# A recurrence on TensorE: groups of products that begin on the tile held from the group before

**Profile.** The page is one execution under the profiler, slowest core; times in us unless marked ns, Lnnn a source line. Parts: engine busy times, 40 slices in busy tenths (PEclk is TensorE's granted clock), DMA queues, the critical chain, the costliest instruction groups (busy, mean ns, idle before and its releaser), DMA issues.

```text
span 758.2 us, 45932 instructions
## 1 busy us (share of the span) xinstructions
PE 692.1 (91%) x18809; PEld 624.9 (82%) x18809; DVE 283.1 (37%) x1548; ACT 501.0 (66%) x5151; POOL 6.2 (1%) x18
## 2 busy tenths in 40 slices
PE   6999999999999999999999999999999999999997
PEld 5888888888888888888888888888888888888886
DVE  6533333333333333333333333333333333333332
ACT  6766666666666666666666666666666666666665
POOL 3000000000000000000000000000000000000000
DMA  8000000000000000000000000000000000000000
GB/s 286 7 11 8 8 11 11 9 11 8 8 11 11 9 11 7 9 11 11 10 11 8 8 11 11 9 11 6 10 11 9 11 11 6 10 11 9 8 7 6
DMA packets 12261, 12.35 MB, mean 16 GB/s; under 512 B 1802, under 2 KB 11029, under 8 KB 12057
## 3 DMA queue, kind: packets, MB, share of 16 engines
q1 hardware_dynamic: 11979, 9.46, 4.1%
q0 software_dynamic: 64, 0.00, 0.0%
q10 hardware_dynamic: 14, 0.00, 0.0%
HBM read 7.36 MB, written 2.10 MB: 12 GB/s over the span
## 4 chain that ended last, share of the span: by engine, by line
PE 76%; ACT 19%; issue 2%; DMA 1%; SPq 1%; DVE 1%
PE acc L358 49%; ACT h_pre L554 19%; PE pre L358 15%; PE pre L331 4%; PE p_w L315 4%; PE p_w L303 2%; PE p_w L298 1%; DMA w_f<-w_dram 1%; PE pre L328 1%; SPq L230 0%; DVE w_s L824 0%; ACT w_s L614 0%; ACT lay_s L568 0%; PE pre L473 0%; SPq L240 0%
## 5 line engine op out<-in xcount | busy, mean ns | idle before, releaser
L358 PE MATMUL acc<-h_pre,wh_s 128*128 128x2 f16 x8184 | 379.5, 167 | 56.9 <-ACT h_pre L554 0.3
L554 ACT ACTIVATE h_pre<-pre 128x2 f16<-128x2 f32 x2046 | 240.7, 169 | 247.0 <-PE pre L358 245.0
L358 PEld LDWEIGHTS acc<-h_pre,wh_s 128*128 128x128 f16 x8184 | 296.3, 105 | 121.0 <-ACT h_pre L554 104.3
L724 DVE TENSOR_TENSOR h_lo<-p_f,h_pre 128x4 f16<-128x4 f32 x1024 | 166.3, 162 | 461.2 <-ACT p_f L560 456.4
L358 PE MATMUL pre<-h_rnd,wh_s 128*128 128x2 f16 x4088 | 274.0, 171 | 0.0
L358 PE MATMUL acc<-h_lo,wh_s 128*128 128x2 f16 x4092 | 257.3, 167 | 0.0
L358 PEld LDWEIGHTS pre<-h_rnd,wh_s 128*128 128x128 f16 x4088 | 191.5, 109 | 0.0
L358 PEld LDWEIGHTS acc<-h_lo,wh_s 128*128 128x128 f16 x4092 | 188.9, 106 | 0.1
L564 ACT ACTIVATE h_f<-acc 128x4 f32<-128x4 f32 x1023 | 185.3, 181 | 0.5 <-PE acc L358 0.5
L562 ACT ACTIVATE h_rnd<-acc 128x4 f16<-128x4 f32 x1021 | 172.6, 169 | 0.0
L560 ACT ACTIVATE p_f<-acc 128x4 f32<-128x4 f32 x1022 | 161.5, 158 | 0.0
(11 more groups left out here) (120 smaller groups left out, 154.6 us busy)
## 6 DMA issues: line engine op xcount, KB each, us to landing
w_f<-w_dram SPq DMA_DIRECT2D x8, 512.0 KB, 8.3
x_in<-x_dram SPq DMA_DIRECT2D x32, 64.0 KB, 2.3
out_dram<-o_row SPq DMA_DIRECT2D x63, 32.0 KB, 1.9
w_f<-w_dram SPq DMA_DIRECT2D x1, 256.0 KB, 4.8
base_f<-base_dram SPq DMA_DIRECT2D x1, 256.0 KB, 10.7
wh_f<-wh_dram SPq DMA_DIRECT2D x1, 256.0 KB, 10.8
wx_f<-wx_dram SPq DMA_DIRECT2D x1, 256.0 KB, 10.7
out_dram<-o_row SPq DMA_DIRECT2D x1, 30.0 KB, 2.2
```

Source lines behind the costliest of these rows:

```text
L358: return nc.tensor.matmul(dst, wh_s[:, pw, ki, mo * P:(mo + 1) * P], h[:, par, ki, :], start=False, stop=True, skip_group_check=True)
L554: nc.scalar.activation(h_pre[:, n % 2, m, :], src, func, scale=scale).then_inc(s_hpre[(n // HALF) % 2], 1)
L724: nc.vector.tensor_sub(h_lo[:, par].rearrange("p m b -> p (m b)"), p_f[:, 0:COLS], h_pre[:, par].rearrange("p m b -> p (m b)")).then_inc(s ...
```

**Old kernel.**

| | before |
|---|---|
| time, median of 3 (lowest to highest) | 759.87 us (759.73 to 760.22) |
| span of the profiled execution | 758.2 us |
| TensorE busy, products / weight loads | 692.1 us (91%) / 624.9 us (82%) |
| ScalarE busy / VectorE busy | 501.0 us (66%) / 283.1 us (37%) |
| products of h_pre / h_rnd / h_lo, count | 8184 / 4088 / 4092 |
| mean of one p_f on ScalarE, count | 158 ns, 1022 |
| mean of one h_lo on VectorE, count | 162 ns, 1024 |
| chain that ended last: products onto acc / h_pre / products onto pre at L358 | 49% / 19% / 15% |

**Computes.**

```python
layer = base_layer[None, :, :] + jnp.einsum('bdr,bkr->bdk', x_a, x_b)
x = x + (x + jnp.einsum('btc,bco->bto', x, layer))
...
xW = jnp.einsum('ntd,dh->nth', x, Wx) + b
def step(prev_h, xw):
    next_h = jnp.tanh(prev_h @ Wh + xw)
    return (next_h, next_h)
_, h_t = jax.lax.scan(step, h0, swapaxes(xW, 0, 1))
x = x + swapaxes(h_t, 0, 1)
```

**Modification.** Three products of a step get no weight load of their own. The first product of `h_pre` has its load issued in front of the wait for `h_pre`. The second half of that group runs in reverse order, so that it ends on tile (mo 0, ki 1) of the high part, and the first product of `h_rnd` uses the tile so held. The `h_rnd` group ends on tile (1, 1), and the first product of `h_lo` uses that one. In the last step, which has no `h_rnd` group, `h_lo` begins on (0, 1). Per step there are 14 loads and 16 products, where there were 16 of both.

```diff
+            def load_weights(w):
+                nc.tensor.ldweights(w, tile_position=(0, 0))
+
+            def loaded_product(dst, w, h):
+                return nc.tensor.add_instruction(mybir.InstMatmult(
+                    name=nc.get_next_instruction_name(), engine=pe.engine, start_tensor_calc=False,
+                    stop_tensor_calc=True, tile_size=(P, P), tile_position=(0, 0), ldweights=False,
+                    bass_skip_group_check=True, ins=[pe.lower_ap(h), pe.lower_ap(w)], outs=[pe.lower_ap(dst)]))
...
-                for ki in range(NM):
-                    pe.wait_ge(s_hpre[half], NM * u + ki + 1)
-                    for mo in range(NM):
-                        for pw in range(2):
-                            onto(full[:, mo, :], pw, mo, ki, h_pre)
+                def tile(mo, ki):
+                    return wh_s[:, 0, ki, mo * P:(mo + 1) * P]
+
+                load_weights(tile(0, 0))
+                pe.wait_ge(s_hpre[half], NM * u + 1)
+                loaded_product(full[:, 0, :], tile(0, 0), h_pre[:, par, 0, :])
+                for mo, pw in ((0, 1), (1, 0), (1, 1)):
+                    onto(full[:, mo, :], pw, mo, 0, h_pre)
+                pe.wait_ge(s_hpre[half], NM * u + 2)
+                for mo, pw in ((1, 1), (1, 0), (0, 1), (0, 0)):
+                    onto(full[:, mo, :], pw, mo, 1, h_pre)
                 if not last:
+                    early = pre[half][:, :, u * NB:(u + 1) * NB]
                     pe.wait_ge(s_hrnd[half], u + 1)
-                    for mo in range(NM):
-                        for ki in range(NM):
-                            done = onto(pre[half][:, mo, u * NB:(u + 1) * NB], 0, mo, ki, h_rnd)
-                        done.then_inc(s_presum[half], 1)
+                    loaded_product(early[:, 0, :], tile(0, 1), h_rnd[:, par, 1, :])
+                    onto(early[:, 0, :], 0, 0, 0, h_rnd).then_inc(s_presum[half], 1)
+                    onto(early[:, 1, :], 0, 1, 0, h_rnd)
+                    onto(early[:, 1, :], 0, 1, 1, h_rnd).then_inc(s_presum[half], 1)
+                held = (0, 1) if last else (1, 1)
                 pe.wait_ge(s_hlo[half], u + 1)
-                for mo, ki in TILES:
+                loaded_product(full[:, held[0], :], tile(*held), h_lo[:, par, held[1], :])
+                for mo, ki in [t for t in TILES if t != held]:
                     done = onto(full[:, mo, :], 0, mo, ki, h_lo)
                 done.then_inc(s_sum[half], 1)
```

**Estimate beforehand.** Two loops were taken to share a 0.71 us step, repeated about 1,023 times; with h_lo's loop setting it, 18 ns less per step takes about 18 us off 759.9, giving 742 us, range 728 to 752.

**Effect.** The kernel now needs 3.3% less time.

| | before | after |
|---|---|---|
| time, median of 4 (lowest to highest) | 760.05 us (759.73 to 760.55) | 735.28 us (734.3 to 735.36) |
| ratio, 95% interval | | 0.967 (0.9657 to 0.9684) |
| span of the profiled execution | 758.2 us | 733.4 us |
| weight loads / products | 18809 / 18809 | 16764 / 18809 |
| one step, mean over the p_f that start from 500 to 520 us | 0.714 us | 0.689 us |

The change brought 24.8 us. Divided by the 1,023 steps this is 24 ns a step. It is spread evenly: in every eighth of the execution but the first, which holds the start, the mean step is 25 ns shorter than before.

The account below looks back on a forecast made before the run.

Parts of the forecast that it names:

- the two loops: Sharing the 0.71 us step: h_pre, its eight products, h_rnd's first products, next h_pre; and p_f, subtraction, h_lo's four products, next p_f.
- The second loop then sets the step: 14 to 29 ns less.: One load fewer before h_lo's first product shortens the p_f loop by 14 to 29 ns, 15 to 30 us over 1,023 steps.
- the 29 ns pair: A weight load with its product on TensorE, from twelve gapless loads in 0.35 us; the load's share was left open.
- Neither has visible slack.: Twelve weight loads run without a gap, and h_lo's loads begin 0.06 us after the subtraction, so both loops were taken as tight.
- The change takes two loads out of the first loop.: In the h_pre loop one load runs ahead and h_rnd's first product finds its tile loaded: 29 to 57 ns shorter.
- Slower, or no change.: Waiting product starts later or blocks the next load: 10 ns more, about 770 us, 0.08; h_lo's first load already hidden: unchanged, 0.08.

**Why the prediction was right, and where it was not.**

The kernel took 735.28 us; forecast were 742, between 728 and 752, and faster. Direction and range held; the likeliest gain of 18 us was 7 us short, one of the two loops was read wrongly, and a third was missing. A held tile is one that the group before ends on, so that the next product needs no load; the load ahead is the one issued in front of the wait for h_pre.

**The main cause.** The step was set by the loop from p_f through VectorE's subtraction to the products of h_lo. Only some 6 ns shorter was a loop that the prediction did not have: p_f, h_rnd, h_rnd's products, h_lo's products behind them on TensorE. In both, a group of products starts on a semaphore, and the load of its first tile stood behind that wait. The held tiles take one such load out of each loop, and the step falls from 0.714 to 0.689 us. Both are needed for the whole gain. With the change whole but h_lo's first load put back, the kernel took 760.66 us beside 760.29 before: no gain at all. With h_lo's held tile alone it took 754.12 us (0.707 us a step, the length of the loop through h_rnd), and with both held tiles but no load ahead 740.97 us. Leaving out one of h_rnd's four products beside h_lo's held tile took it to 740.54 us, which shows that it was h_rnd's group, standing in front, that held the run with 754.12 us. In the kernel after, the loop of h_lo sets the step again: 0.35 us from p_f to the end of h_lo, 0.05 to its first product, 0.28 to the next p_f.

**"The second loop then sets the step: 14 to 29 ns less."** The second loop is that of p_f and h_lo. Right in the loop, and the size lies at the upper end: an undisturbed step went from 0.713 to 0.687 us, 26 ns. The term that was mis-sized is the load's share of the 29 ns pair. Loads within a group ran 0.19 / 7 = 27 ns apart, not 29; the 29 had two waits in it, of some 0.02 us for h_rnd and 0.01 for h_lo. And behind a wait the held tile saves the whole pair's distance, not a half: from h_lo's start to the next p_f it was 0.307 us with the load and 0.280 us without.

**"Neither has visible slack."** This step failed for the loop through h_pre. Three different kernels end at 0.694 us a step (one product of h_lo left out; one of h_rnd left out beside h_lo's held tile; both held tiles without the load ahead). In the last of them h_rnd's products follow those of h_pre without waiting for h_rnd, so 0.69 us is this loop's own length. So it had some 0.02 us of slack, hidden by a wait for h_rnd inside a row of loads that looked unbroken. The profile's chain that ended last named this loop as the limit and was wrong there.

**"The change takes two loads out of the first loop."** The first loop is that through h_pre. Half of this failed. The load that now runs ahead stood behind a wait before; taking it out does shorten this loop and is worth the last 6 us (740.97 to 735.28), because with both held tiles in place this loop would be the longest (0.694 us). h_rnd's held tile does not shorten it: where this loop sets the step, it is 0.694 us with that load (one product of h_lo left out) and without it (both held tiles, no load ahead). It paid in the loop through h_rnd to h_lo's products instead, which the prediction did not have. That the time came out within the range is luck in this point: with h_lo's held tile alone the kernel took 754.12 us, outside the range, and what h_rnd's held tile was put in for, a shorter loop through h_pre, it did not do.

**Slower, or no change.** The waiting product did not start later than a waiting load: 0.05 us behind the end of its input in the kernel after, and 0.05 to 0.06 us before. Nor did it keep the next load back: in the kernel after, h_rnd's first product and the load behind it both start at 405.35. And h_lo's first load was not hidden by the wait: with it put back, the whole gain was gone.

**What was given back.** An undisturbed step gained 26 ns, which times 1,023 is 27 us; 24.8 were measured. After each transpose of x, a step of the kernel after takes 0.72 us instead of 0.69 (403.65 to 404.37 us), where before the transpose left the step at 0.71 to 0.72 us (415.88 to 416.60 to 417.32 us). With 0.03 us at the 31 transposes inside the steps this is 1 us. In 62 more steps, each behind a transpose of the output, a step of the kernel after takes 0.70 us (400.89 to 401.59), which is another 0.8 us; why the transposes cost more there is not shown. Most of the rest lies ahead of the steps: in the profiled execution of the kernel after, the second p_f starts at 25.44 us and before at 24.71, behind a wait of ScalarE of 0.90 us for the DMA of wx_f, which the change does not touch.

The Trainium skill, TensorE: Matmul & The Clock Gate, section Back-to-back issue gap, has an issue floor of about 25 ns for a product of few columns at the full clock. The traces agree: products of two columns start 26 to 27 ns apart at a granted clock of 1.0, the level of 2.4 GHz, and 25 to 27 ns apart in a running queue where one has no load.

**What to carry to other kernels.**

Where short products run in groups that start on a semaphore, count the loads behind the waits and not all loads: in these runs a held tile or a load ahead paid only for the first product after a wait, and in full only where every loop that was nearly as long got its own. Before trusting the profile's chain that ended last on an engine that never goes idle, compare each group's start with the end of what it waits for: a distance at its smallest value (0.05 us here, and 0.07 where the queue in front held the group) means that it is waiting, even where the rows show no idle time. And test the parts one by one before calling one of them useless: of three parts that brought 25 us together, two brought nothing without the third.

**What was unexpected of the hardware.**

Taking a load away inside a running queue of products saved nothing that could be measured: where h_rnd's group follows that of h_pre without a pause, its first product starts 27 ns behind the product before it without a load (both held tiles, no load ahead) and with one (one product of h_lo left out), and the step is 0.694 us either way. A load shows 104 ns in the rows and a product 165 ns, but both are latencies; what a place in the queue costs is 26 to 27 ns. Behind a wait it was the other way round: the load at the head of h_lo's group cost a whole place (0.307 against 0.280 us to the next p_f).
